# Key tiles of 128 tokens, and a mask added by one-pass bf16 products

### What does this kernel compute?

```python
# shifted block: tokens of one window that come from different regions do not see each other
mask = np.where(diff == 0, 0.0, -100.0)
attn = einsum('bwhnd,bwhmd->bwhnm', q, k) * scale + mask
attn = softmax(attn)
# linear attention: keys of all tokens, weighted by cos and sin of the position
k = elu(x @ wk.T + bk) + 1
kv_cos = einsum('bshx,bshz->bhxz', k * cos, v)
kv_sin = einsum('bshx,bshz->bhxz', k * sin, v)
```

### What was edited?

The keys are cut into 24 tiles of 128 tokens (six of each group), and a 25th step takes the 16 tokens that remain of each group: group g is computed from a 32-column slice whose first 16 tokens were done already, their cos and sin weights being zero. The position weights move from packed constants into a tile `wave`, which is made at the start by transposes. The mask's factors are copied to bf16 tiles at the start and multiplied from there. The three tables that weave the two streams are new. Cut to its core:

```diff
+KTILE = 128
+KCOLS = QTOK // KTILE
+REST = QTOK - 32
+KSTEPS = KCOLS * GROUPS + 1
-AFTER_PE = (1, 3, 0, 1, 1, 1, 0, 2, 0, 0, 3, 3, 4, 3, 0, 1, 3, 0, 2, 2, 1, 2, 0, 1, 2, 1, 0, 2, 0, 0, 2, 1, 2, 2, 1,
+AFTER_PE = (1, 4, 0, 0, 1, 2, 1, 0, 0, 0, 3, 4, 1, 3, 0, 1, 0, 0, 1, 1, 4, 2, 0, 0, 5, 2, 0, 4, 0, 0, 2, 2, 2, 0, 3,
...
# TensorE, scores
-                        last[i] = mm(dst, C("maskq")[rows, kindno * WTOK:(kindno + 1) * WTOK],
-                                     C("maskk")[rows, kindno * HEADS * WTOK:(kindno + 1) * HEADS * WTOK], start=False)
+                        last[i] = mm(dst, maskqb[rows, kindno * WTOK:(kindno + 1) * WTOK],
+                                     maskkb[rows, kindno * HEADS * WTOK:(kindno + 1) * HEADS * WTOK], start=False)
...
# TensorE, turn
-                        for k, c in enumerate(range(4 * half, min(4 * half + 4, TILES))):
-                            last = nc.tensor.transpose(bank[0:TILE, k * 128:(k + 1) * 128], lxh[:, c * TILE:(c + 1) * TILE], ident)
+                        for k, c in enumerate(range(4 * half, min(4 * half + 4, KCOLS))):
+                            last = nc.tensor.transpose(bank[:, k * 128:(k + 1) * 128], lxh[:, c * KTILE:(c + 1) * KTILE], ident)
+                        if half == 1:
+                            for g in range(GROUPS):
+                                r = slice(32 * g, 32 * g + 32)
+                                last = mm(bank[r, 256:256 + CH], lxh[r, REST:QTOK], ident[r, r])
...
# TensorE, key
-                    if k < KEYS:
+                    if k < KSTEPS - 1:
-                        g, c = k // TILES, k % TILES
+                        g, c = k // KCOLS, k % KCOLS
...
-                        mm(bank[0:TILE, :], xsa[:, g, c * TILE:(c + 1) * TILE], wsa[:, 0, :], stop=False)
-                        mm(bank[0:TILE, :], xsb[:, g, c * TILE:(c + 1) * TILE], wsb[:, 0, :], start=False).then_inc(l_fill(("zk", k)), 1)
-                    if k >= 3 and k % 2 == 1:
+                        mm(bank[:, :], xsa[:, g, c * KTILE:(c + 1) * KTILE], wsa[:, 0, :], stop=False)
+                        mm(bank[:, :], xsb[:, g, c * KTILE:(c + 1) * KTILE], wsb[:, 0, :], start=False).then_inc(l_fill(("zk", k)), 1)
+                    elif k == KSTEPS - 1:
+                        bank = l_claim(pe, n, ("zk", k))
+                        for g in range(GROUPS):
+                            mm(bank[32 * g:32 * g + 32, :], xsa[:, g, REST:QTOK], wsa[:, 0, :], stop=False)
+                        for g in range(GROUPS):
+                            last = mm(bank[32 * g:32 * g + 32, :], xsb[:, g, REST:QTOK], wsb[:, 0, :], start=False)
+                        last.then_inc(l_fill(("zk", k)), 1)
+                    if k >= 3 and k % 2 == 1 or k == KSTEPS + 1:
...
-                        for odd in range(2):
+                        for odd in range(min(2, KSTEPS - k)):
...
# ScalarE and VectorE, key
-                    nc.scalar.activation(ex[0:TILE, s[1] % 3, :], bank[0:TILE, :], ACT.Exp, bias=C("minus1", TILE)).then_inc(e_ready, 1)
+                    nc.scalar.activation(ex[:, s[1] % 3, :], bank[:, :], ACT.Exp, bias=C("minus1")).then_inc(e_ready, 1)
-                    V.scalar_tensor_tensor(out=kf[:, k % 4, :], in0=ex[0:TILE, k % 3, :], scalar=1.0,
-                                           in1=lbank[lplace[("zk", k)][0]][0:TILE, :], op0=ALU.min, op1=ALU.max).then_inc(k_ready, 1)
+                    V.scalar_tensor_tensor(out=kf[:, k % 4, :], in0=ex[:, k % 3, :], scalar=1.0,
+                                           in1=lbank[lplace[("zk", k)][0]][:, :], op0=ALU.min, op1=ALU.max).then_inc(k_ready, 1)
...
# VectorE, once at the start
+            V.tensor_copy(maskqb[:, :], C("maskq"))
+            V.tensor_copy(maskkb[:, :], C("maskk")).then_inc(masks_ready, 1)
```

More of the change, by code:

```diff
@@ L173, in linear_steps @@
     steps += [("parts", j) for j in range(2)] + [("turn",)]
-    steps += [("key", k) for k in range(KEYS + 2)]
+    steps += [("key", k) for k in range(KSTEPS + 2)]
     steps.append(("state",))
@@ L232, in linear_fills @@
         elif s[0] == "key":
-            if s[1] < KEYS:
+            if s[1] < KSTEPS:
                 f.append((ROTA[s[1] % 3], ("zk", s[1])))
@@ L268, in linear_fills @@
     return f
-AFTER_PE = (1, 3, 0, 1, 1, 1, 0, 2, 0, 0, 3, 3, 4, 3, 0, 1, 3, 0, 2, 2, 1, 2, 0, 1, 2, 1, 0, 2, 0, 0, 2, 1, 2, 2, 1,
[L273 to L280, removed]
+AFTER_PE = (1, 4, 0, 0, 1, 2, 1, 0, 0, 0, 3, 4, 1, 3, 0, 1, 0, 0, 1, 1, 4, 2, 0, 0, 5, 2, 0, 4, 0, 0, 2, 2, 2, 0, 3,
+            1, 3, 1, 0, 1, 1, 0, 1, 2, 2, 4, 4, 4, 2, 1, 1, 1, 1, 0, 1, 1, 3, 4, 0, 2, 3, 2, 1, 1, 3, 4, 4, 4, 1, 2,
+            0, 2, 0, 1, 1, 0, 3, 0, 2, 1, 1, 0, 1, 2, 7, 4, 9, 0, 0, 1, 0, 0, 0)
+AFTER_ACT = (2, 2, 3, 1, 0, 0, 0, 0, 1, 0, 0, 8, 1, 1, 0, 2, 0, 0, 0, 2, 4, 2, 0, 4, 2, 1, 1, 0, 2, 1, 2, 1, 3, 0, 3,
+             4, 0, 0, 0, 0, 0, 5, 1, 0, 7, 0, 2, 0, 3, 1, 1, 6, 0, 1, 2, 0, 2, 3, 1, 2, 3, 2, 1, 1, 2, 7, 0, 5, 0, 0,
+             0, 3, 3, 1, 1, 0, 0, 1, 2, 3, 0, 0, 0, 8, 0, 0, 16, 0, 0, 1, 0, 0, 0)
+AFTER_DVE = (1, 5, 0, 1, 0, 1, 0, 1, 0, 0, 4, 2, 2, 0, 2, 0, 2, 0, 1, 1, 0, 6, 0, 2, 5, 0, 0, 1, 1, 2, 3, 3, 0, 0, 2,
+             1, 0, 1, 0, 2, 4, 0, 3, 0, 6, 0, 2, 0, 0, 8, 1, 0, 1, 1, 2, 1, 3, 1, 3, 1, 3, 3, 1, 4, 2, 3, 0, 4, 3, 2,
+             2, 0, 3, 0, 0, 2, 0, 0, 1, 2, 2, 1, 9, 0, 1, 1, 9, 3, 0, 0, 0, 0, 0)
 def merged_steps(after=AFTER_PE):
@@ L322, in build @@
         rs = sb("rs", [128, 2, HALF])
+        maskqb = sb("maskqb", [128, 3 * WTOK], BF16)
+        maskkb = sb("maskkb", [128, 3 * HEADS * WTOK], BF16)
         xh = sb("xh", [128, 2, 2 * HALF])
@@ L338, in build @@
         lxh = sb("lxh", [128, QTOK])
-        xs = sb("xs", [TILE, KEYS, 2, CH])
+        xs = sb("xs", [KTILE, KSTEPS, 2, CH])
         ex = sb("ex", [128, 3, BANK])
-        kf = sb("kf", [TILE, 4, FEAT])
+        wave = sb("wave", [KTILE, 2, KSTEPS])
+        kf = sb("kf", [KTILE, 4, FEAT])
         gs = sb("gs", [128, FEAT])
@@ L389, in build @@
         packs_early, packs_late = sem("packs_early"), sem("packs_late")
-        masks_placed = sem("masks_placed")
+        masks_placed, masks_ready = sem("masks_placed"), sem("masks_ready")
         setup_pe, setup_dve = sem("setup_pe"), sem("setup_dve")
@@ L460, in build @@
             l_read[("acc", j)] = (y_ready, 2, j)
-        for k in range(KEYS):
-            l_read[("zk", k)] = (k_ready, KEYS, k)
+        for k in range(KSTEPS):
+            l_read[("zk", k)] = (k_ready, KSTEPS, k)
         l_read[("g",)] = (gs_ready, 1, 0)
@@ L618, in _ @@
             pe.wait_ge(setup_dve, 2)
-            pe.wait_ge(masks_placed, 16 * (GROUPS - 1))
             ident = C("ident")
@@ L629, in late @@
                                   raw("lwd")[r:r + 32, c * CH:(c + 1) * CH])
+                    for c in range(KCOLS):
+                        nc.tensor.transpose(lbank[c // 3][:, 128 * (c % 3 + 1):128 * (c % 3 + 2)], C("cs")[:, c * KTILE:(c + 1) * KTILE], ident)
+                    for g in range(GROUPS):
+                        r = slice(32 * g, 32 * g + 32)
+                        last = mm(lbank[2][r, 128:160], lrs[r, 0, 0:32], ident[r, r])
                     last.then_inc(setup_pe, 1)
                 elif part == len(LATE_STEPS) - 1:
+                    pe.wait_ge(masks_ready, 1)
                     pe.wait_ge(setup_dve, 4)
@@ L808, in linear @@
                             pe.wait_ge(split_placed[g], 16 * len(SPLIT_SLOTS) * (n + 1))
-                        mm(bank[0:TILE, :], xsa[:, g, c * TILE:(c + 1) * TILE], wsa[:, 0, :], stop=False)
-                        mm(bank[0:TILE, :], xsb[:, g, c * TILE:(c + 1) * TILE], wsb[:, 0, :], start=False).then_inc(l_fill(("zk", k)), 1)
-                    if k >= 3 and k % 2 == 1:
-                        k -= 3
+                        mm(bank[:, :], xsa[:, g, c * KTILE:(c + 1) * KTILE], wsa[:, 0, :], stop=False)
[4 more added lines that the diff above has]
+                            mm(bank[32 * g:32 * g + 32, :], xsa[:, g, REST:QTOK], wsa[:, 0, :], stop=False)
+                        for g in range(GROUPS):
+                            last = mm(bank[32 * g:32 * g + 32, :], xsb[:, g, REST:QTOK], wsb[:, 0, :], start=False)
+                        last.then_inc(l_fill(("zk", k)), 1)
+                    if k >= 3 and k % 2 == 1 or k == KSTEPS + 1:
+                        k -= 3 if k < KSTEPS + 1 else 2
                         bank = l_claim(pe, n, ("g",)) if k == 0 else lbank[lplace[("g",)][0]]
@@ L816, in linear @@
                             pe.wait_ge(xs_ready, nth(n, 2, 1))
-                        pe.wait_ge(k_ready, nth(n, KEYS, k + 1))
-                        for odd in range(2):
[L819 to L822, removed]
+                        pe.wait_ge(k_ready, nth(n, KSTEPS, min(k + 1, KSTEPS - 1)))
+                        for odd in range(min(2, KSTEPS - k)):
+                            g, c = (k + odd) // KCOLS, (k + odd) % KCOLS
```

(39 more changed lines are left out.)

### What does the profiler show before the change?

The page is one execution under the profiler, slowest core; times in us unless marked ns, Lnnn a source line. Parts: engine busy times, 40 slices in busy tenths (PEclk is TensorE's granted clock), DMA queues, the critical chain, the costliest instruction groups (busy, mean ns, idle before and its releaser), DMA issues.

```text
span 6606.2 us, 138047 instructions
## 1 busy us (share of the span) xinstructions
PE 6058.8 (92%) x57845; PEld 3105.8 (47%) x57908; DVE 4619.1 (70%) x9657; ACT 3453.4 (52%) x6721; POOL 411.9 (6%) x164
## 2 busy tenths in 40 slices
PE   7999999999999999999999999999999999999997
PEld 4444444444444444444444544444444444444442
DVE  4677676677677676777776766777776767767775
ACT  3555455554555554555545555545555455555452
POOL 0000000000000000000000000000000000000000
PEclk7999999999999999999999999999999999999998
DMA  1000000000000000000000000000000000000000
GB/s 49 8 23 23 22 13 13 23 23 23 16 15 17 23 23 23 12 14 23 23 23 16 18 13 23 23 23 14 11 23 23 23 17 17 13 23 23 21 14 20
DMA packets 93115, 131.17 MB, mean 20 GB/s; under 512 B 22092, under 2 KB 75468, under 8 KB 91992
## 3 DMA queue, kind: packets, MB, share of 16 engines
q1 hardware_dynamic: 92504, 122.34, 7.4%
HBM read 19.48 MB, written 12.85 MB: 5 GB/s over the span
## 4 chain that ended last, share of the span: by engine, by line
PE 61%; DVE 29%; ACT 8%; issue 2%; DMA 0%; SPq 0%; ACTq 0%; DVEq 0%
PE lbank L605 32%; PE wbank L605 23%; PE wbank L706 5%; DVE vbd L1195 4%; DVE pr L1208 3%; DVE mx L1206 3%; DVE qf L1287 2%; DVE kf L1273 2%; DVE qf L1323 2%; ACT ex L1015 2%; ACT pts L978 1%; DVE xs L1266 1%; ACT pr L975 1%; ACT xw L953 1%; DVE xl L1221 1%
## 5 line engine op out<-in xcount | busy, mean ns | idle before, releaser
L1297 DVE TENSOR_TENSOR qf<-qf,lbank 128x392 f32<-128x392 f32 x1024 | 534.7, 558 | 379.8 <-PE lbank L605 367.0
L978 ACT ACTIVATE pts<-wbank 98x392 f32<-98x392 f32 x1024 | 506.4, 495 | 510.6 <-PE wbank L706 510.4
L1008 ACT ACTIVATE ex<-lbank,cst 112x512 f32<-112x512 f32 x896 | 576.6, 685 | 325.6 <-PE lbank L605 325.6
L1273 DVE SCALAR_TENSOR_TENSOR kf<-ex,lbank 112x512 f32<-112x512 f32 x896 | 582.3, 682 | 217.2 <-ACT ex L1008 216.4
L1057 POOL TENSOR_TENSOR kbd<-ks,cst 128x1568 f32<-128x1568 f32 x128 | 359.2, 2827 | 5939.3 <-DVE ks L1187 5939.3
L975 ACT ACTIVATE pr<-pr 113x392 f32<-113x392 f32 x1024 | 539.7, 527 | 349.5 <-DVE pr L1208 344.9
L1015 ACT ACTIVATE ex<-lbank,cst 128x392 f32<-128x392 f32 x1024 | 551.2, 585 | 311.6 <-PE lbank L605 308.1
L1206 DVE TENSOR_REDUCE mx<-wbank 113x8 f32<-113x392 f32 x1024 | 573.3, 560 | 179.4 <-PE wbank L605 175.9
L605 PE MATMUL wbank<-xh,wts 128*128 128x392 f32 x1536 | 578.0, 516 | 97.7 <-DVE xh L1178 68.7
L706 PE MATMUL wbank<-cst,pr 113*98 113x113 f32 x4096 | 603.0, 270 | 55.9 <-ACT pts L978 51.0
L1287 DVE SCALAR_TENSOR_TENSOR qf<-ex,lbank 128x392 f32<-128x392 f32 x1024 | 533.8, 558 | 121.6 <-ACT ex L1015 116.5
(11 more groups left out here) (163 smaller groups left out, 9235.4 us busy)
## 6 DMA issues: line engine op xcount, KB each, us to landing
qf<-lxh SPq DMA_DIRECT2D x512, 98.0 KB, 2.2
xsa<-lxparts SPq DMA_DIRECT2D x512, 49.0 KB, 1.9
xin<-x_dram SPq DMA_DIRECT2D x32, 392.0 KB, 4.5
xsb<-lxparts SPq DMA_DIRECT2D x256, 49.0 KB, 1.9
out_dram<-yo SPq DMA_DIRECT2D x32, 392.0 KB, 3.2
qf<-weights_dram SPq DMA_DIRECT2D x1, 1600.0 KB, 6.1
qf<-consts_dram SPq DMA_DIRECT2D x1, 1536.0 KB, 10.7
cst<-consts_dram SPq DMA_DIRECT2D x1, 1434.0 KB, 7.5
```

The source lines that it names most:

```text
L978: nc.scalar.activation(pts[:, (u - 2) % PTS_SLOTS, :, :, :].rearrange("p a b (m q) -> p (a b) m q", m=2), bank[0:2 * WTOK, :].rearrange("p ...
L1008: nc.scalar.activation(ex[0:TILE, s[1] % 3, :], bank[0:TILE, :], ACT.Exp, bias=C("minus1", TILE)).then_inc(e_ready, 1)
L1273: V.scalar_tensor_tensor(out=kf[:, k % 4, :], in0=ex[0:TILE, k % 3, :], scalar=1.0, in1=lbank[lplace[("zk", k)][0]][0:TILE, :], op0=ALU.mi ...
L1297: V.tensor_tensor(qf[:, u, :], qf[:, u, :], bank[:, 0:HALF], ALU.mult).then_inc(qn_ready, 1)
```

### How fast was the old version?

| | before |
|---|---|
| median of 3 runs | 6607.38 us (6606.69 to 6607.82) |
| the profiled execution's own time | 6608.05 us |
| its span | 6606.2 us |
| busy: TensorE / VectorE / ScalarE | 6058.8 us (92%) / 4619.1 us (70%) / 3453.4 us (52%) |
| chain that ended last, by engine | TensorE 61%, VectorE 29%, ScalarE 8%, issue 2% |
| key features, 112 tokens x 512, first bf16 product | 896, 398 ns each |
| state products, 112 tokens deep | 1792 records, 618 ns each, 484.2 us busy |
| mask products, fp32 | 960 records, 330 ns each, 120.0 us busy |
| exp and min-max of key features | 896 each, 685 and 682 ns |

### Did it help?

Change in run time: -1.7%.

The changed kernel takes 6492.62 us (median of 4 runs, 6488.31 to 6493.73) against 6607.03 us for the kernel before (median of 4 runs, 6604.05 to 6607.82). The ratio is 0.9826, with a 95% interval of 0.9809 to 0.9843: 114.4 us less. The profiled execution took 6493.73 us, its span is 6492.0 us.

A forecast was written before the change was run, and what follows sets the result against it. TensorE was taken as the limit in both changed stretches; keys 75 us plus mask 54 us make about 129 us, of which about 85% is kept, 110 to 120 us, with about 1 us of set-up: 6490 us, range 6435 to 6555.

The forecast's parts named there:

- The keys' term: Key steps: four tiles less save 2.0 us, one product less 1.0 us; net of the remainder step about 2.35 us an image, 75 us over 32 images.
- the shorter work of VectorE and ScalarE: Keys: both engines lose three key operations of 0.68 us each per image, which helps a little.
- The mask's term: Masked score steps: a one-pass round costs about 0.09 us, not 0.33; seven rounds save 1.7 us an image, 54 us in all.
- The rate: Whole span: some saving turns into waiting where VectorE's and ScalarE's chains lag; about 85% is kept, 110 to 120 us.
- The step that failed: Key stretch: TensorE is busy 40.78 of 41.00 us, so its time removed there should leave the span almost one for one.
- way to the other side: New tables place VectorE's work worse; idle of 17 us an image grows by over 4 us, ending near 6620 us; slower 0.04.

### Why was the prediction right in its time, and what it missed?

The prediction was 6490 us, the time is 6492.6 us (median), 114.4 us less than before. The main cause of the outcome is TensorE work taken out, 2.5 us an image in the keys and 1.7 us in the mask, together with an order in which TensorE does not wait for what VectorE frees. "Order" is what the three tables set: how the window work and the linear work of two images are woven on each engine. In the order of before the same work took 6599.2 us, only 7.8 us less than the kernel before.

All runs beside each other (medians in us; an order made for other work has three key steps taken out or put in):

| work | order of before | new order |
|---|---|---|
| 28 key tiles, fp32 mask | 6607.0 | 6709.7 |
| 24 key tiles and a remainder, fp32 mask | 6629.0 | 6550.6 |
| 24 key tiles and a remainder, bf16 mask | 6599.2 | 6492.6 |

TensorE's clock is a part of these times. In some images it falls to 1.2 GHz for a short stretch, called a fall here; where one stands alone, the image is mostly 1.2 to 1.8 us longer. The profiled executions show how often it falls, and what an image (from its first transposes to those of the next) takes without it:

| kernel | image without a fall, median, us | falls in 30 full images |
|---|---|---|
| before | 200.36 | 28 |
| before, in the new order | 203.73 | 19 |
| key tiles with fp32 mask, order of before | 200.74 | 34 |
| key tiles and bf16 mask, order of before | 199.57 | 40 |
| key tiles with fp32 mask, new order | 198.19 | 18 |
| changed kernel with TensorE's key work put back | 198.85 | 27 |
| changed kernel with the tables of before behind the first half | 196.98 | 18 |
| changed kernel | 197.98 with one fall | 29 |

- **The keys' term: 2.35 us an image.** Right in mechanism and near in size. The remainder step took 0.55 us, not the estimated 0.6 to 0.7 us, so the saving is 2.5 us. With three pairs of bf16 products and one joint fp32 product put back on TensorE alone, the changed kernel was 71 us slower, 2.2 us an image. That leaves little for the shorter work of VectorE and ScalarE, which the prediction said would help a little; it was not tried alone.
- **The mask's term: 0.24 us a round, seven rounds, 1.7 us an image.** Right. A masked pair of score steps fell from 1.14 to 0.89 us. With the mask's products in fp32 again the kernel took 6550.6 us, 58 us more.
- **The rate: about 85% of the sum kept, as some of the saving turns into waiting.** Right in number, and not for that reason. The rows give 2.5 + 1.7 = 4.2 us an image, about 135 us over 32 images, and 114 us came out, 85%. But each part put back alone cost nearly its full price, 71 and 58 us, together 129 us, so in the new order little of the saving had turned into waiting. In TensorE's own account 142.0 us of busy time went and 27.8 us of idle time came, and the wait that accounts for most of it comes with the new order whatever the work: TensorE waited 13.4 us for the query features before and 41.0 us after (other waits moved by 6 us or less), and it is 40.8 us in the kernel before with the new tables. That the two came out at 85% is luck.
- **The step that failed: that TensorE time removed in the key stretch leaves the span almost one for one, because TensorE is busy 40.78 of 41.00 us there.** In the new order it did leave (2.2 of 2.5 us an image), but not for the reason given: that share was read in the order of before, and there the same work taken out left the stretch as long. Busy time says that TensorE does not wait, not that the others are far ahead. At one score pair of the kernel before, the bank came free 0.27 us before TensorE asked for it. In the order of before, with the keys' work taken out, TensorE waited there for 1.28 us, and in the whole key stretch its busy time fell from 43.39 to 40.25 of 44.00 us while the stretch stayed as long. With the key tiles alone in that order the kernel was 23 us slower than before, about half of it by more falls of the clock. The Trainium skill says in "Perfetto Trace Analysis", Identifying the Most-Contended Engine, that matmul busy share is a poor measure of how near TensorE is to its roof; here it was a poor measure of what a saving in it is worth, too.
- **The tables were counted only as a risk.** The prediction's way to the other side was an order that adds over 4 us of idle time an image. That an order can do so is real, but these new tables are what keeps the saving, and no term of the prediction says so; that they fit the new work was assumed. With the new tables in the first half of the image and those of before behind, the kernel took 6492.3 us, so the first half, where all keys and half of the queries lie, decides. And the tables are no gain by themselves: the kernel before in the new order took 6709.7 us, 103 us more. What each order is worth depends on the work that it was laid for, so the 114 us can't be split into a part of the work and a part of the order.
- **The clock** did not enter the sum. Between the kernel before and the changed one that did no harm: 28 and 29 falls in 30 full images. In the changed kernel they come once an image, in the gate stage; in the kernel before, 18 images had none and 7 had three. One fall cost 1.4 us in the kernel with the fp32 mask, which showed images with it (199.60 us) and without (198.18 us). Between the two orders of the changed work it does not cancel: an image without a fall is 2.6 us longer in the order of before than with the new tables in the first half, 83 of the 107 us between their times, 68 of them idle time of TensorE; the rest of the 107 us goes with 40 falls against 18.

What stays open: the order of before was adapted in one way only, by taking out key steps 8, 17 and 26. Another choice may lose less; that was not tried. So 6599.2 us is the time of one adapted order, not of the best old order. The new order was adapted to the old work in one way only, too, and why an order has more falls of the clock than another is not shown.

### What carries over to other kernels?

Where two streams of work are woven in a fixed order, work taken from the busiest engine is worth its time only where the next instruction's inputs are ready that much earlier (here 0.27 us of lead at one hand-over, where a key step and a joint product of 1.5 us were taken out): read in the timeline how long before its use each bank or buffer was freed, not only the waits that exist. Lay the order anew with each change of the work, and judge work and order together; a change tried in the old order alone would have been thrown away here (1.0032 with the key tiles, 0.9989 with the mask too), and the order alone even more so (1.0157; ratios to the kernel before). Compare images at the same clock before a difference is put down to waiting. Partitions that an operation leaves unused were free to fill here: 128 cost what 112 did (685 and 682 ns a key operation).

### What did the runs show of the hardware?

The same kernel can have image times that differ by 1.4 us with the same work, by whether the TensorE clock falls to 1.2 GHz once in it. The changed kernel with its mask in fp32 spread four runs over 25 us (6531 to 6556 us) with a granted clock from 0.984 to 0.979, where the other kernels here spread over 2 to 9 us. In the changed kernel nearly every image had one such stretch, at the same place (about 174 us behind the image's first transposes), and every image took 198 us; the next rows are from there, TensorE in the changed kernel, with the same product once in the slow stretch (1.64 us) and once behind it (0.82 us):

```profile
2743.51 0.80 PE L612 MATMUL lbank<-identb,gparts 112*96 112x112 bf16 x7 [0.52 <-DVE gparts L1414]
2744.11 1.64 PE L612 MATMUL wbank<-xw,cst 128*128 128x392 f32 x2
...
2747.09 0.82 PE L612 MATMUL wbank<-xw,cst 128*128 128x392 f32 x2
```
